# Residual of two feed-forwards: a halved input added by VectorE, or by an identity matmul in PSUM

**Profile.** The page is one execution under the profiler, slowest core; times in us unless marked ns, Lnnn a source line. Parts: engine busy times, 40 slices in busy tenths (PEclk is TensorE's granted clock), DMA queues, the critical chain, the costliest instruction groups (busy, mean ns, idle before and its releaser), DMA issues.

```text
span 584.9 us, 9680 instructions
## 1 busy us (share of the span) xinstructions
PE 515.4 (88%) x3308; PEld 377.7 (65%) x3308; DVE 416.8 (71%) x1224; ACT 265.6 (45%) x461; POOL 215.3 (37%) x235
## 2 busy tenths in 40 slices
PE   5869797997999999999989988978889998889793
PEld 3658696894556555555548877866746964554693
DVE  4977939529786787989755795979665827984681
ACT  5873142323765666577585343444312306940230
POOL 1270634440231322222243433544741633147163
PEclk9999799999999999999999998989999999979897
DMA  6140547542535225222507133213113120111210
GB/s 210 31 143 4 185 152 174 170 132 82 164 94 165 81 93 164 60 82 83 164 15 313 49 116 110 65 59 101 34 43 84 43 80 21 36 43 57 76 38 24
DMA packets 42208, 56.17 MB, mean 96 GB/s; under 512 B 5842, under 2 KB 22768, under 8 KB 41904
## 3 DMA queue, kind: packets, MB, share of 16 engines
q1 hardware_dynamic: 40112, 51.73, 28.7%
q0 software_dynamic: 2048, 3.83, 2.0%
HBM read 40.77 MB, written 15.07 MB: 95 GB/s over the span
## 4 chain that ended last, share of the span: by engine, by line
PE 49%; DVE 26%; issue 9%; ACT 7%; POOL 4%; DMA 3%; SPq 0%; POOLq 0%; DVEq 0%; ACTq 0%
PE ps L1335 6%; PE ps L1187 6%; PE ps L1304 5%; PE ps L1189 5%; PE ps L1188 5%; PE ps L1320 5%; PE ps L1421 5%; DVE tile_max L923 4%; PE ps L1262 4%; DVE xn L819 3%; PE ps L1458 2%; PE ps L1307 2%; DVE stats L805 2%; POOL disp L566 1%; ACT sil L644 1%
## 5 line engine op out<-in xcount | busy, mean ns | idle before, releaser
L923 DVE TENSOR_REDUCE tile_max<-ps 128x4 f32<-128x512 f32 x160 | 101.9, 684 | 21.5 <-PE ps L1304 13.2
L644 ACT ACTIVATE sil<-ps 128x512 f32<-128x512 f32 x72 | 43.0, 598 | 92.3 <-PE ps L1189 92.1
L1187 PE MATMUL ps<-xh,wuh 128*128 128x512 f32 x144 | 64.2, 446 | 14.8 <-DVE act L910 7.7
L661 ACT ACTIVATE arena_f<-ps 128x512 f32<-128x512 f32 x112 | 61.5, 600 | 25.9 <-PE ps L1320 25.5
L1320 PE MATMUL ps<-arena_r,krow 128*128 128x512 f32 x160 | 69.4, 446 | 0.6 <-DMA arena_r<-mrow 0.4
L1304 PE MATMUL ps<-arena_r,qrow 128*128 128x512 f32 x160 | 66.5, 426 | 3.5 <-DVE tile_max L923 3.4
L1458 PE MATMUL ps<-maskb,identb 128*128 128x512 bf16 x268 | 64.4, 393 | 5.2 <-ACT mgb L622 5.2
L540 POOL TENSOR_TENSOR xs<-veps,mhalf 128x4 f32<-128x4 f32 x24 | 25.9, 1079 | 108.7 <-DVE veps L812 108.6
L1189 PE MATMUL ps<-xl,wuh 128*128 128x512 f32 x144 | 58.9, 409 | 0.0
L1188 PE MATMUL ps<-xh,wul 128*128 128x512 f32 x144 | 58.5, 406 | 0.0
L558 POOL TENSOR_SCALAR_AFFINE_SELECT arena_f<-arena_f 128x512 f32<-128x512 f32 x32 | 20.4, 638 | 87.3 <-ACT arena_f L661 87.3
(11 more groups left out here) (202 smaller groups left out, 1179.6 us busy)
## 6 DMA issues: line engine op xcount, KB each, us to landing
xf<-cw_rows SPq DMA_DIRECT2D x44, 256.0 KB, 3.9
cwb_own<-cw_rows SPq DMA_DIRECT2D x20, 256.0 KB, 3.5
arena_f<-in_w SPq DMA_DIRECT2D x2, 2048.0 KB, 10.2
qrow<-q_rows SPq DMA_DIRECT2D x16, 192.0 KB
arena_r<-k_rows SPq DMA_DIRECT2D x64, 48.0 KB
krow<-k_rows SPq DMA_DIRECT2D x16, 192.0 KB
arena_r<-q_rows SPq DMA_DIRECT2D x64, 48.0 KB
disp<-empty SPq DMA_DIRECT2D x2, 1056.0 KB, 8.5
```

Source lines behind the costliest of these rows:

```text
L644: sc.activation(sil[:, n % 2, :], GU[n % 2][:, 0, :], ACT.Silu).then_inc(silu_done, 1)
L661: sc.activation(pt[k][:, :, P * (t - k):P * (t - k) + P], src, ACT.Exp, scale=DH ** -0.5).then_inc(exp_done, 1)
L923: v.tensor_reduce(tile_max[g % 2][:, t, k, :], src, X, ALU.max).then_inc(max_done, 1)
L1187: pe.matmul(dst, ah, bh, start=start, stop=False)
```

**Starting point.**

| | before |
|---|---|
| device time, median of 3 | 585.87 us |
| profiled execution: time, span | 586.93 us, 584.9 us |
| mean granted TensorE clock | 0.968 |
| busy: PE, DVE, ACT, POOL | 88%, 71%, 45%, 37% |
| chain that ended last: PE, DVE, issue, ACT, POOL | 49%, 26%, 9%, 7%, 4% |
| `up` and the like, L1187 to L1189 | 64.2, 58.5 and 58.9 us busy in 144 each |
| `dn`, L1262, input in `act` (one of its groups) | 37.7 us busy in 272 instructions |
| PE busy from 340 to 372 us, part of F1 | 27.44 of 32 us |
| PE busy from 404 to 432 us, end of F1 | 22.50 of 28 us |
| `half_in`, L827 | 8 instructions, median 681 ns |

**Task.**

```python
x = x + 0.5 * L0_ffn(layernorm(x))      # stage F0, mixture of experts, top 4 of 16, all experts computed
x = x + attention(layernorm(x))         # stage AT
x = x + 0.5 * L0_ffn(layernorm(x))      # stage F1, same weights as F0
x = x + 0.5 * L1_ffn(layernorm(x))      # stage M0, top 1 of 8, with capacity
x = x + recurrence(layernorm(x))        # stage RG
x = x + 0.5 * L1_ffn(layernorm(x))      # stage M1

def L0_ffn(xn):                         # xn: (4, 512, 128), already normed
    ...
    y = experts(xn) + shared(xn)
    return xn + y                       # so F0 and F1 give  x + 0.5 * xn + 0.5 * y
```

**Change tried.**

`half_in` is gone. Ahead of the four matmuls of k = 0, `dn` now makes one float32 matmul of 512 columns with the identity as the weights and the batch's `xn` as the moving data; it opens the accumulation in the batch's PSUM bank, so that the four behind it no longer do. `add_y` is as it was, and half of the bank now holds half of `xn` too.

```diff
-            def half_in(st, b):
-                L = ln[st, b]
-                v.wait_ge(ln_xn, L + 1)
-                sl = slice(TB * b, TB * b + TB)
-                did(v.scalar_tensor_tensor(xs[:, sl, 0:P], xn[:, sl, :], 0.5, xs[:, sl, 0:P], ALU.mult, ALU.add))
...
                     if name == "T":
                         lo(st, n)
-                        if st in (ST_F0, ST_F1) and (st, n) != (ST_F0, 0):
-                            half_in(st, n)
...
                     if key == "f0" and i == NK:
-                        half_in(ST_F0, 0)
                         v.wait_ge(krow_zero, 2)
...
                 if k == 0 and s == 1 and b < 2:
                     pe.wait_ge(pv_read, NG)
+                if k == 0:
+                    pe.matmul(YF[b % 2], ident, xn[:, TB * b:TB * b + TB, :].rearrange("p t d -> p (t d)"),
+                              start=True, stop=False, skip_group_check=True)
                 for j in range(TB):
                     ins = pe.matmul(YF[b % 2][:, P * j:P * j + P], slot_of(s, i)[:, P * j:P * j + P],
-                                    wds[:, (k - 1) % NK, :], start=(k == 0 and j == 0), stop=(k == NK - 1),
+                                    wds[:, (k - 1) % NK, :], start=False, stop=(k == NK - 1),
                                     skip_group_check=True)
                 ins.then_inc(dn_done, 1)
```

**Predicted.** The prediction took TensorE to bound both feed-forwards for long stretches. Two to four of eight matmuls, 1.7 to 3.4 us, less about 1 us from VectorE, left about +1.5 us: 587.3 us, within 584.5 to 590.5 us.

**After the run.** The edit cost 0.71% of the run time.

The changed kernel took 592.62 us (median of 20 runs, 588.24 to 594.57). Timed beside it, the kernel before took 589.22 us (median of 20 runs, 584.06 to 595.83), where the three runs known ahead of the prediction had 585.87 us. The ratio is 1.0071, with a 95% interval of 1.0048 to 1.0094: about 0.7% slower. It is taken over fast executions alone, which leaves out the two of the kernel before that lay over 1.5% above its fastest (593.27 and 595.83 us), so it is a little larger than the quotient of the two medians (1.0058). Timed again on another occasion, the same change gave 1.0024, with an interval of 0.9987 to 1.0060 (first experiment).

The account below looks back on a forecast made before the run.

Parts of the forecast that it names:

- the base: Time of the whole kernel before the change, 585.87 us from three runs, on which the forecast difference was set.
- The price of one matmul: Each added float32 matmul of 512 columns takes about 0.85 us of TensorE, 6.8 us for all eight.
- Which of them count: Over the eight batches of both feed-forwards, between two and four added matmuls reach the end, the others hidden in waits.
- Hidden as forecast: First feed-forward: first falls where ScalarE is behind, second before a 2.68 us GpSimd wait; second feed-forward: last three before waits.
- Counted in full as forecast: First feed-forward's fourth matmul, before unbroken TensorE work, and second feed-forward's first, before a norm, cost their full 0.85 us.
- The third of the first feed-forward: The matmul in that feed-forward's third batch, about 0.85 us, is partly taken up by later waits.
- the 1.7 to 3.4 us that were allowed: Cost reaching the kernel's end if between two and four of the eight added matmuls count.
- What VectorE gives back: Of 4.8 us removed, about 1 us returns, from the first feed-forward at 45 to 49 us, which VectorE sets.

Follow-up runs that it names:

- first experiment: The changed kernel timed once more with no edit, against the kernel before: 589.74 us (median of 12), ratio 1.0024.

**Why the prediction was wrong in its numbers, and what it had right.**

The forecast was 587.3 us, 1.5 us over the kernel before, within 584.5 to 590.5 us, and 93% for a change within 1%. The change is within 1%, on the slower side, but the time of 592.62 us lies outside the range. Of the miss of 5.3 us, 3.35 us is the base, 1.1 us is the difference at equal clock (2.6 us in place of 1.5 us), and 0.8 us is scatter that was not attributed.

**The main cause of the measured outcome.** The identity matmul costs TensorE 0.86 us in each of the eight batches, and in three of them nothing waits behind it that could take it up. In the third and fourth batches of the first feed-forward, and in the first batch of the second, the step between two of VectorE's products grew from 2.29 to 3.14 us, or by the same 0.85 us, in both traces of the changed kernel: 2.6 us. Each step was unchanged in a second trace of the kernel before. With the matmul alone added and the VectorE operation kept, the kernel took 593.07 us against 586.67 us, 4.2 us more at equal clock, so the matmul is what slows it. With the VectorE operation alone removed it took 589.10 us, and at equal clock 0.5 us less, with an error of 0.6 us; removed from the kernel that has the matmul, the same operations gave back 1.6 us, with an error of 0.7 us. So the 4.8 us of VectorE work that the matmul replaces were worth about 1 us, and the matmuls cost about 3.6 us (4.2 us in the one comparison, 3.1 us in the other). Together the change costs 2.6 us at equal granted clock (32 executions against 64, error 0.4 us), or 3.4 us if the 12 longest executions of the kernel before are left out. By the first figure the rest of the 3.4 us between the two medians of 20 runs, and of the 4.2 us that the ratio of 1.0071 gives, is scatter: timed again beside the kernel before, the changed kernel's ratio was 1.0024. It isn't a lower clock that the change brings, since the mean clocks of the changed kernel and of the kernel before are 0.9613 and 0.9611.

**The base, which failed first.** The prediction took 585.87 us, the median of three runs, for the kernel before, and gave its scatter little room, though one of the three had taken 589.09 us. Over 20 runs that kernel's median is 589.22 us, in a span from 584.06 to 595.83 us. The forecast of +1.5 us on that base would be 590.7 us, still 1.9 us short. The range was drawn around the difference, while the time is a difference and a base, and the base is uncertain by more than the difference is large. The clock goes with about half of the variance in its 64 executions, and two traces of the unchanged kernel have spans of 584.9 us at a mean granted clock of 0.968 and 589.4 us at 0.957. The Trainium skill says in "TensorE: Matmul & The Clock Gate", under "What's actually happening", that the window in which the hardware looks at TensorE's activity is free-running and doesn't restart with the kernel, so where the clock changes is not the same from run to run. These two traces agree: in one batch, the third of the second feed-forward, they hold 3.2 and 7.0 us at the lower level, from about 384 us in the one and from about 392 us in the other.

**The price of one matmul: right.** It was put at about 0.85 us, from four matmuls of 128 columns that took 0.81 us together; it measured 0.86 us.

**Which of them count: right in seven batches, and too low in one.** Hidden as forecast were the first and second of the first feed-forward (the wait for GpSimd behind the second shrank from 2.68 to 1.82 us) and the second, third and fourth of the second. Counted in full as forecast were the last of the first feed-forward and the first of the second. The third of the first feed-forward was expected to be partly taken up; it came through with 0.85 us. Three matmuls make 2.6 us, the middle of the 1.7 to 3.4 us that were allowed. But the kernels' times ask for about 3.6 us (error 0.45), so the matmuls are the term of the sum that most likely came out too small, by about 1 us (against the kernel without the VectorE operations they cost 3.1 us, error 0.7, which three matmuls would satisfy); where the part beyond the three places arises is open (below).

**What VectorE gives back: right in size, as far as the errors allow.** The prediction took off 1 us, for two operations near 45 and 48 us, in a stretch where TensorE waited for VectorE. There the products did come 1.18 us earlier, measured against the kernel with the matmul alone, but 0.9 us of it was lost again within four units, where TensorE set the pace. A second gain was not counted: in the first batch of the second feed-forward one step between products became 0.69 us shorter, and another 0.22 us longer (0.42 and 0.22 us in the second trace of the changed kernel). The two places together are 0.5 to 0.8 us in the traces. The times give 0.5 us (error 0.6) without the matmul and 1.6 us (error 0.7) with it, so 1 us is neither refuted nor pinned down, and that it came out near is in part luck, since the place that was named kept only 0.3 us.

**What first looked like the cause, and is not.** The first pair of traces lost 2.83 us in the third batch of the second feed-forward, and the clock there was 0.84 in place of 0.95. It was easy to blame the longer TensorE list. But the kernel that had only the VectorE operation removed lost the same 2.85 us there without any new matmul, and a second trace of the unchanged kernel also had the longer slow stretch (0.89). It follows two waits of TensorE for VectorE, of 2.62 and 1.88 us in that second trace: with 14 discarded matmuls put into these two waits of the changed kernel the clock of that window was 1.00 and the stretch was gone in the one trace taken, and the mean clock of 12 executions rose from 0.9613 to 0.9688.

**What stays open.** The three places in the traces hold 2.6 us of the 4.2 us (error 0.6 us) that the matmul alone costs over the kernel before, and 2.6 us of the 6.0 us that a second set of matmuls adds. One further part of the latter is a wait of 2.08 us in attention that the profile puts down to nothing. The stages behind the second feed-forward, which were not touched, are another candidate: there all six traces of edited kernels lose 1.6 to 3.3 us, with longer stretches at the lower clock level (a clock of 0.93 from 424 to 575 us in the first trace of the changed kernel, 0.97 in both of the kernel before), and two traces of the unchanged kernel agree within 0.12 us. But the kernel with only the VectorE operations removed loses 1.6 us there as well, so if this belongs to the edits, it belongs to any of them: it would then lie in both figures against the kernel before, the 4.2 us and the 0.5 us, and not in the 3.1 and 1.6 us between edited kernels. Two traces are too few to tell it from chance, and the equal mean clocks of all executions speak for chance. Whether hidden matmuls cost something through later falls of the clock was not isolated.

**What to carry to other kernels.**

Here work moved from an engine with slack onto the engine that sets the pace cost its full time wherever that engine's list ran on without a wait. So take each batch by itself and ask whether a wait stands between the added work and the next thing that others wait for. Before the size of a change of less than 1% is read from one pair of traces, take a second trace of the unchanged kernel: here it differed from the first by 4.5 us, more than the change. State a time forecast with the base's own scatter in it, and compare executions at equal granted clock, with their means and not only with their medians. Where each half of a change can be built alone, measure each half both with and without the other: one comparison had the VectorE operations at 0.5 us, the other at 1.6 us.

**What the runs showed of the hardware.**

The mean granted clock of one program on one core ran from 0.948 to 0.973 over 64 executions, and 0.01 of it went with 2.9 us of about 590 us (slope over six kernels, error 0.25 us). A fall of the clock inside a stretch that TensorE sets cost 2.85 us with 10.2 us at the lower level, against 3.2 us in the other trace: 0.41 us for each further microsecond. Filling two waits of TensorE near 381 and 386 us raised the mean clock of the kernel from 0.9613 to 0.9688, yet shortened it by only 0.8 us, with an error of 0.5 us.
